# A mixture-of-experts layer regrouped: one pair of sequences dense, three routed together, stores from another queue

### What does this kernel compute?

```python
x = x + gated_delta_net(ln(x))      # 8 key heads, 16 value heads of 64, a recurrence over the 256 tokens of a sequence
# first layer of experts: T = 2048 tokens, D = 128, H = 176, E = 8, K = 2
scores = softmax(xf @ gate_w.T); idx = top_k(scores + gate_b, 2)
rw     = scores at idx, 0 elsewhere                      # (T, E)
h  = silu((xf @ w1[e] + b1[e]) * (xf @ w3[e] + b3[e]))   # every e
y  = sum_e rw[:, e] * (h_e @ w2[e] + b2[e])
x  = x + y + shared_expert(xf)                           # same form, always on
x  = x + attention_block(ln(x))     # 16 heads of 8, causal, rotary, then an MLP of 512
# second layer of experts: H = 128, F = 512, E = 8, K = 2, gelu, plus a shared expert and the input itself
x  = x + moe(ln(x))
```

### What does the change do?

The first layer's pair 0 is no longer routed: all eight experts are computed for all of its tokens (`up_first` for 14 tiles of 128 hidden columns, `down_first` for four chunks) and VectorE sums them with the routing weights (`merge_first`), most of it inside the last two iterations. Pairs 1, 2 and 3 of that layer form one group of 12 chunks and 31 tiles, all in the score slots of turn 0, each slot behind one of the six score units. Their rows are fetched pair by pair. The second layer's groups stay, with their slots moved: ten tiles of fifteen among the scores and five behind, all done within the turn. The blocks of four results are stored from ScalarE's DMA queue and no longer from SyncE's, which now only loads. At the end the combine of the third pair's second layer stands behind the last pair's tiles on VectorE, and its fetch behind the last scatter on GpSimd. Buffers, banks, constants and weight loads are laid out anew to fit this. The core of the diff, with the parts that follow from it cut:

```diff
-GROUPS = (("f", (0,)), ("f", (1,)), ("f", (2, 3)), ("m", (0,)), ("m", (1,)), ("m", (2,)), ("m", (3,)))
+GROUPS = (("f", (1, 2, 3)), ("m", (0,)), ("m", (1,)), ("m", (2,)), ("m", (3,)))
...
+FETCHES = tuple((g, p, k) for g, (_, pairs) in enumerate(GROUPS) for k, p in enumerate(pairs))
...
-TURN_GROUP = (2, 3, 4, 5)
-LAST_GROUP = 6
+LOGIT_BANK = (6, 7, 7, 7, 7)
+COUNT_BANK = (6, 7, 7, 7, 0)
+LAST_GROUP = 4
 SLOTS = (
-    {"u0": (0, 2), "u1": (2, 5), "u2": (5, 8), "u3": (8, 11), "u4": (11, 14), "u5": (14, 17), "proj": (17, 20), "mlp": (20, 23)},
-    {"u2": (0, 1), "u3": (1, 3), "u4": (3, 5), "u5": (5, 7), "proj": (7, 11), "mlp": (11, 15)},
-    {"u2": (0, 1), "u3": (1, 3), "u4": (3, 5), "u5": (5, 7), "proj": (7, 11), "mlp": (11, 15)},
-    {"u2": (0, 1), "u3": (1, 3), "u4": (3, 5), "u5": (5, 7), "proj": (7, 11), "mlp": (11, 15)},
+    {"u0": (0, 5), "u1": (5, 10), "u2": (10, 15), "u3": (15, 20), "u4": (20, 25), "u5": (25, 31)},
+    {"u1": (0, 2), "u2": (2, 4), "u3": (4, 6), "u4": (6, 8), "u5": (8, 10), "proj": (10, 13), "mlp": (13, 15)},
+    {"u1": (0, 2), "u2": (2, 4), "u3": (4, 6), "u4": (6, 8), "u5": (8, 10), "proj": (10, 13), "mlp": (13, 15)},
+    {"u1": (0, 2), "u2": (2, 4), "u3": (4, 6), "u4": (6, 8), "u5": (8, 10), "proj": (10, 13), "mlp": (13, 15)},
 )
+DONE_IN_SCORES = tuple(slots["u5"][1] for slots in SLOTS)
+DONE_IN_TURN = tuple(max(hi for _, hi in slots.values()) for slots in SLOTS)
+UP_ORDER = (*range(E, E + 4), *range(E), E + 4, E + 5)
...
             load_pair(PAIRS - 1)
-            blocks_of(0)
-            blocks_of(1)
-            for g in range(2, len(GROUPS)):
-                blocks_of(g)
-                if g > 3:
-                    final_rows(g - 4)
+            sp.dma_start(a_b2, t["a_b2"].partition_broadcast(P)).then_inc(s["w_c_in"], 16)
+            sp.dma_start(a_w1, t["a_w1"]).then_inc(s["w_c_in"], 16)
+            sp.dma_start(a_w2, t["a_w2"]).then_inc(s["w_c_in"], 16)
+            sp.dma_start(m_up, t["shared_up"][0, :, :]).then_inc(s["w_c_in"], 16)
+            sp.dma_start(m_down, t["shared_down"]).then_inc(s["w_c_in"], 16)
+            for g in range(len(GROUPS)):
+                if g >= 3:
+                    final_rows(g - 3)
+                for k in range(BLOCKS[g]):
+                    load_block(g, k)
+            final_rows(PAIRS - 2)
...
-            weights(0, W_RING, 10)
-            inverse_root("f", 2)
-            scatter(1, 0, CHUNKS[1])
-            weights(0, 10, 11)
             inverse_root("f", 3)
-            weights(0, 11, TILES[0])
-            weights(1, 0, W_RING)
-            fetch(0)
+            pool.wait_ge(s["x_updated"], CH * SEQS)
+            pool.memset(many["weight"][:, :, E:E + 1], 1.0)
             pool.memset(v_aug[:, :, :, AD:AV], 0.0).then_inc(s["v_pad"], 1)
             pool.wait_ge(s["v_pad"], 1)
             pool.memset(v_aug[:, :, :, AD:AD + 1], 1.0).then_inc(s["v_pad"], 1)
-            weights(1, W_RING, 8)
             for k, _ in A_NORMS:
                 inverse_root(k, 0)
-            weights(1, 8, TILES[1])
-            scatter(2, 0, CHUNKS[2])
-            weights(2, 0, W_RING)
-            fetch(1)
+            scatter(0)
+            weights(0, 0, 3)
+            pool.wait_ge(s["sent0"], 16 * SENT[0])
+            weights(0, 3, W_RING)
 
             def turn(i):
-                g = TURN_GROUP[i]
-                slots = SLOTS[i]
-                early = W_RING - LAG[GROUPS[g][0]]
-                in_scores, in_proj = min(slots["u5"][1] + early, TILES[g]), min(slots["proj"][1] + early, TILES[g])
-                weights(g, W_RING, in_scores)
+                early = W_RING - LAG[GROUPS[i][0]]
+                in_scores, in_turn = min(DONE_IN_SCORES[i] + early, TILES[i]), min(DONE_IN_TURN[i] + early, TILES[i])
+                weights(i, W_RING, in_scores)
+                if i == 0:
+                    fetch(0)
                 if i + 1 < PAIRS:
                     for k, _ in A_NORMS:
                         inverse_root(k, i + 1)
+                if i < 2:
+                    fetch(1 + i)
+                in_proj = min(SLOTS[i].get("proj", (0, DONE_IN_SCORES[i]))[1] + early, TILES[i])
                 inverse_root("n5", i)
-                weights(g, in_scores, in_proj)
+                weights(i, in_scores, in_proj)
                 inverse_root("n6", i)
-                weights(g, in_proj, TILES[g])
-                if i > 0:
-                    fetch(g)
-                scatter(3 + i, 0, G)
-                weights(3 + i, 0, W_RING)
-                if i == 0:
-                    fetch(g)
+                weights(i, in_proj, in_turn)
+                if 0 < i < PAIRS - 1:
+                    fetch(2 + i)
+                scatter(1 + i)
+                weights(i, in_turn, TILES[i])
+                weights(1 + i, 0, W_RING)
 
             for i in range(PAIRS):
                 turn(i)
+            fetch(PAIRS + 1)
             weights(LAST_GROUP, W_RING, TILES[LAST_GROUP])
-            fetch(LAST_GROUP)
+            fetch(PAIRS + 2)
...
             def made_of_tile(g, k):
 
                 j, b = TILE0[g] + k, BLOCK0[g] + k // 4
                 act.wait_ge(s["down_psum"], j + 1)
-                after(act, f"stored{b % 2}", 16 * (b // 2))
-                act.activation(y_ring[:, b % 2, k % 4, :], ps[:, tile_banks(g, j)[2], 0:P], ACT.Copy)\
-                    .then_inc(s["y_ready"], 1)
+                if k % 4 == 0:
+                    after(act, f"stored{b % 2}", 16 * (b // 2))
+                if k % 4 == 0 and k > 0:
+                    store_block(g, k // 4 - 1)
+                act.activation(y_ring[:, b % 2, k % 4, :], ps[:, tile_banks(j)[2], 0:P], ACT.Copy).then_inc(s["y_ready"], 1)
+                if k == TILES[g] - 1:
+                    store_block(g, k // 4)
+            def store_block(g, k):
+                b = BLOCK0[g] + k
+                lo, hi = 4 * k, min(4 * (k + 1), TILES[g])
+                act.wait_ge(s["y_ready"], TILE0[g] + hi)
+                act.dma_start(rows_of(made[g])[:, lo:hi, :], y_ring[:, b % 2, 0:hi - lo, :]).then_inc(s[f"stored{b % 2}"], 16)
 
...
+            def up_first(k):
+                if k >= 2:
+                    pe.wait_ge(s["sf_prod"], k - 1)
+                i = UP_ORDER[k]
+                for j, w in enumerate((w1, w3)):
+                    mm = pe.matmul(ps[:, first_bank(k) + j, :], w[:, i * P:(i + 1) * P], hT0, start=True, stop=True)
+                mm.then_inc(s["sf_up"], 1)
+            def down_first(c):
+                cs = slice(c * P, (c + 1) * P)
+                if c == 3:
+                    pe.wait_ge(s["merged"], 1)
+                for e in range(E):
+                    if c == 0 and e % 2 == 0:
+                        pe.wait_ge(s["sf_hid"], 3 + e // 2)
+                    o = ps[:, DOWN0[c] + e % 2, (e // 2) * P:(e // 2 + 1) * P]
+                    pe.matmul(o, hid0[:, e, cs], w2[:, e, :], start=True, stop=False)
+                    pe.matmul(o, hid0[:, E + e // 2, cs], w2r[:, e, :], start=False, stop=True)
+                if c == 0:
+                    pe.wait_ge(s["sf_hid"], UP0 // 2)
+                    pe.wait_ge(s["rwT_ready"], 1)
+                if c >= 2:
+                    pe.wait_ge(s["merged"], c - 1)
+                o = ps[:, 7 - c % 2, 0:P]
+                pe.matmul(o, hid0[:, E + 4, cs], w2[:, E, :], start=True, stop=False)
+                pe.matmul(o, hid0[:, E + 5, cs], w2r[:, E, :], start=False, stop=False)
+                pe.matmul(o, rwT[:, cs], b2[:, :], start=False, stop=True).then_inc(s["sf_down"], 1)
...
             turn_heads(SEQS - 1, 1, 0)
-            tiles(0, 5, 6)
+            up_first(12)
             turn_heads(SEQS - 1, 1, 1)
             project_out(SEQS - 1, SEQS, 1, False)
-            tiles(0, 6, 11)
+            up_first(13)
+            pe.wait_ge(s["x_updated"], CH * SEQS)
+            turn_f(1)
+            pe.wait_ge(s["rw_ready"], 1)
+            turn_weights(0, 6)
+            pe.wait_ge(s["sf_prod"], UP0)
             turn_f(2)
-            tiles(0, 11, TILES[0])
+            down_first(0)
+            down_first(1)
             turn_f(3)
-            tiles(1, 0, 2)
-            route_f(2)
-            tiles(1, 2, 6)
-            counts(2)
-            tiles(1, 6, TILES[1])
-            shared_up(2, 0, (5, 6), ())
-            shared_up(2, 1, (2, 7), (("base_added", 2), ("slots_ready", 3)))
-            turn_weights(2, 0, (("prod_done", TILE0[2]),))
-            shared_down(2, 1)
+            pe.wait_ge(s["f_hT"], PAIRS)
+            down_first(2)
+            down_first(3)
+            pe.wait_ge(s["merged"], 3)
+            route_f()
...
+            def merge_first(me, half):
+                rw = few["weight"]
+                chunks = range(CH * half, CH * (half + 1))
+                for c in chunks:
+                    dve.wait_ge(s["sf_down"], c + 1)
+                    me.did(dve.tensor_tensor(x_all[:, c, :], pair_in[:, c, :], ps[:, 7 - c % 2, 0:P], ALU.add))
 ```

(192 more changed lines are left out.)

588 lines of the change are left out of this document (298 added, 290 removed).

### Where does the old version spend its time?

The page is one execution under the profiler, slowest core; times in us unless marked ns, Lnnn a source line. Parts: engine busy times, 40 slices in busy tenths (PEclk is TensorE's granted clock), DMA queues, the critical chain, the costliest instruction groups (busy, mean ns, idle before and its releaser), DMA issues.

```text
span 1543.8 us, 28311 instructions
## 1 busy us (share of the span) xinstructions
PE 1187.1 (77%) x10951; PEld 914.2 (59%) x10983; DVE 917.4 (59%) x2516; ACT 669.8 (43%) x1450; POOL 542.1 (35%) x465
## 2 busy tenths in 40 slices
PE   4779898989989898986756477777687787778753
PEld 3456666666757576765646356555556556565553
DVE  6898989999999998762523434435342533522300
ACT  4655574747475656442223133354153243334311
POOL 4241614334351616143344272212612421511342
PEclk8778798999989898966967699699699889889977
DMA  2009600000000000002234332310512332241153
GB/s 79 14 2 177 206 11 2 11 1 5 8 2 11 3 8 2 28 2 63 70 103 132 91 122 87 99 41 24 180 29 82 106 96 68 82 143 47 57 184 108
DMA packets 89540, 99.75 MB, mean 65 GB/s; under 512 B 14983, under 2 KB 73104, under 8 KB 89280
## 3 DMA queue, kind: packets, MB, share of 16 engines
q0 software_dynamic: 17360, 59.46, 12.3%
q1 hardware_dynamic: 70448, 38.36, 9.3%
q10 hardware_dynamic: 1600, 0.12, 0.1%
HBM read 76.82 MB, written 28.20 MB: 68 GB/s over the span
## 4 chain that ended last, share of the span: by engine, by line
PE 40%; DVE 27%; issue 17%; ACT 6%; DMA 4%; POOL 3%; SPq 0%; ACTq 0%; POOLq 0%; DVEq 0%
PE ps L1693 7%; PE ps L1704 4%; DVE arena L2162 4%; DVE arena L2260 4%; DMA arena<-sent 3%; DVE arena L2263 3%; PE ps L1537 2%; PE ps L1937 2%; PE ps L1479 2%; PE ps L1550 2%; PE ps L1398 2%; DVE arena L2233 1%; PE ps L1381 1%; PE ps L1680 1%; DVE arena L2235 1%
## 5 line engine op out<-in xcount | busy, mean ns | idle before, releaser
L1693 PE MATMUL ps<-arena 128*128 128x128 f32 x904 | 154.0, 325 | 45.5 <-issue 23.7
L1693 PEld LDWEIGHTS ps<-arena 128*128 128x128 f32 x904 | 139.2, 235 | 56.0 <-issue 50.8
L2162 DVE SCALAR_TENSOR_TENSOR arena<-ps,conv_w,arena 128x255 f32<-128x255 f32 (+2 forms) x384 | 162.5, 475 | 10.0 <-ACT arena L894 5.3
L2472 DVE COPY arena<-ps 128x128 f32<-128x128 f32 x113 | 32.6, 289 | 179.7 <-PE ps L1680 165.7
L1704 PE MATMUL ps<-arena 128*128 128x128 f32 x692 | 113.1, 308 | 5.7 <-ACT arena L1068 5.7
L667 POOL TENSOR_TENSOR o_rstd<-ssq,half_power 128x16 f32<-128x16 f32 x16 | 47.1, 2942 | 194.3 <-DVE ssq L2301 194.3
L1680 PE MATMUL ps<-con,arena 128*128 128x128 f32 x113 | 38.9, 344 | 97.2 <-DMA arena<-sent 40.1
L1704 PEld LDWEIGHTS ps<-arena 128*128 128x128 f32 x692 | 102.6, 222 | 7.5 <-ACT arena L1057 4.8
L680 POOL TENSOR_SCALAR arena<-arena 32x1024 f32<-32x1024 f32 x32 | 88.5, 2765 | 51.2 <-DVE arena L2274 49.1
L1061 ACT ACTIVATE arena<-ps 128x512 f32<-128x512 f32 x60 | 35.8, 597 | 159.4 <-PE ps L1693 159.4
L2260 DVE TENSOR_TENSOR arena<-arena 128x30 f32<-128x30 f32 (+14 forms) x240 | 95.1, 396 | 7.3
(11 more groups left out here) (309 smaller groups left out, 3074.0 us busy)
## 6 DMA issues: line engine op xcount, KB each, us to landing
arena<-sent SPq DMA_DIRECT2D x23, 256.0 KB, 5.2
made<-arena SPq DMA_DIRECT2D x23, 256.0 KB, 3.0
sent<-nought SPq DMA_DIRECT2D x6, 960.0 KB, 10.3
table_m<-in_routed_up SPq DMA_DIRECT2D x1, 2048.0 KB, 13.0
table_m<-in_routed_down SPq DMA_DIRECT2D x1, 2048.0 KB, 17.4
table_f<-in_w SPq DMA_DIRECT2D x3, 512.0 KB, 10.4
sent<-nought SPq DMA_DIRECT2D x1, 1472.0 KB, 10.6
arena<-sent SPq DMA_DIRECT2D x7, 192.0 KB, 3.1
```

Source lines behind the costliest of these rows:

```text
L1693: mm = pe.matmul(ps[:, bank, i * P:(i + 1) * P], w[:, a:a + P], xT[:, j % XT_RING, :], start=True, stop=True)
L2162: ins = dve.scalar_tensor_tensor(conv_tile(f, m)[:, sh:SEQ], ps[:, PAIR_BANK[p], j * SEQ:(j + 1) * SEQ - sh], conv_w[:, m, TAPS - 1 - sh:T ...
```

### How long did it take before?

| | before |
|---|---|
| median of 3 runs | 1547.49 us (1539.01 to 1548.09) |
| profiled execution, own time | 1545.7 us |
| its span | 1543.8 us |
| TensorE busy with matmuls | 1187.1 us (77%) |
| VectorE busy | 917.4 us (59%) |
| ScalarE busy | 669.8 us (43%) |
| GpSimd busy | 542.1 us (35%) |
| mean granted clock of TensorE | 0.853 |

### Did it help?

Run time went down by 6.6%.

The changed kernel takes 1444.76 us (median of 4 runs, 1441.12 to 1451.0) against 1547.79 us for the kernel before: a ratio of 0.9345, 95% interval 0.9292 to 0.9398. The span of the profiled execution is 1448.9 us, 94.9 less than before.

What follows compares the result with a forecast made beforehand. No engine is full where the change acts; latency of successive tiles and DMA waits bounds it. Terms -66 - 17 - 18 - 10 + 23 + 15 + 10 gave -63, taken as -57 us: 1490 us, range 1455 to 1525.

Steps and rivals of the forecast that it cites:

- roughly one such wait goes in each turn and the tail: -15 to -20: Input-block loads queued behind stores wait about 4.6 us; stores elsewhere remove about one wait per turn and tail, summed as -18.
- the tail's -10: In the tail, the 13.7 us wait before the last tiles loses a fetch and a combine: -10 us.
- tiles -66: First layer's 53 tiles become 31; the 22 removed priced at about 3 us each, some running beside other work: -66 us.
- the hole -17: TensorE's 26.7 us chain wait, put down to two routers on VectorE, should go, but four up-steps enter there: -17 us.
- down products +23: Dense pair's 76 down products at 0.44 us, 33 us on the path, less 10 for pair 0's shared expert: +23 us.
- scatter +15: Scatter of 12 chunks, 24 writes taking 31 us before any tile, half covered by three pairs' shared experts: +15 us.
- the fetch of pair 1 +10: Fetch, combine and norms of pair 1 now stand behind the last of the 31 tiles: +10 us.
- The dense pair's up-steps: 14 up-steps at 2.1 us, about 30 us, mostly in waits of the last iteration; some expected to show.
- The strongest way to be slower: Up-steps lengthen the last iteration 30 us, scatter delays tiles 31 us, removed tiles mostly hidden: about 1565 us; slower chance 0.06.

### Why was the prediction wrong?

The direction held; the size was off by 46 us, and nearly all of that lies in the term for the stores and in the new slots, which had no term.

**The main cause of the outcome.** The 103 us have two parts that were measured apart. The regrouping with the dense pair and the reordered tail, with stores on SyncE's queue and the old slots, gives 38 us (1510.22 us, ratio 0.9759, 0.9678 to 0.9841). The stores and the slots without the regrouping give 47 us (1497.47 us, ratio 0.9686, 0.9649 to 0.9723), and on top of the regrouping 65. That 103 is 18 more than 38 and 47 together is within what the intervals leave open. So the larger part is stores and slots, and either by itself does more than half of it on top of the regrouping: the stores alone give 55 us (1510.22 to 1454.84), the slots alone 36 (1510.22 to 1474.42).

What the stores do is shown: input blocks no longer wait in program order behind stores of results. With the stores alone put back on SyncE's queue 30 us are lost, the 31 tiles of turn 0 take 103.5 us instead of 80.8, and TensorE stands 16.8 us among them for input blocks where it stood for none. With the loads moved one place ahead in that same queue all 30 us return (1445.07 us).

**The failed step: "roughly one such wait goes in each turn and the tail: -15 to -20".** This term is what moving the stores should save in waits for input blocks. With the tail's -10 it made -28 us for all that is not the regrouping. Measured from the regrouping alone, stores and slots are worth 65 us (1510.22 to 1444.76). Before the change TensorE waited for input blocks 13.2 us between the last iteration and turn 0, 12.3 us in turn 0 and 14.6 us behind it, 40 us in 11 waits; the prediction had looked at one of them and multiplied by turns instead of by blocks. With the regrouping alone there were 15 such waits, 55.6 us. Of these 15.9 us are the wait before the last group's first tile, behind its scatter, which the changed kernel has too. The others fell from 39.7 to 7.5 us. That is about half of the 65 us. Idle time of TensorE understates such a wait: with the regrouping alone, turn 1 has two loads on the chain of waits for 11 us, and TensorE idle for 5.3 us before their tiles.

```profile
1068.52 5.85 DMA arena<-sent
...
1121.30 5.13 DMA arena<-sent
```

How the 65 us divide beyond that is not shown. The new slots were not priced at all. In the old ones four tiles, one block, stand in a row behind the projection and four behind the MLP. With the stores put back alone, turns 1 to 3 do not lengthen; with the slots put back alone, by at most 7 us each; with both put back, by 12 to 14 each (135.6, 133.0 and 139.3 us against 123.4, 119.9 and 125.2). That a score unit between pairs of tiles gives a late load time to land is the reading that fits; it was not tried apart.

**The mechanism that the prediction named held, but another queue is not needed for it.** It said that loads queue behind stores and that another queue frees them. The Trainium skill says in "DMA: Bandwidth & Descriptors", section "Issuing engines are not separate DMA queues", that DMAs of all issuing engines run on the same 16 DMA engines, and that issuing from several saves only the sequencer's time to initiate them. The runs agree that the queue as such buys nothing: stores on SyncE's queue in a better order take 1445.07 us and stores on ScalarE's 1444.76. But in the worse order a place behind a store cost 30 us, since the store held the load until its own result was there.

**The sum for the regrouping came out, partly by luck.** Its terms, tiles -66, the hole -17, down products +23, scatter +15 and the fetch of pair 1 +10, make -35, or -45 with the tail's -10; the regrouping alone, with the reordered tail in it, measured -38 (25 to 50 us gained by the interval). Inside, the places differ. By the prediction's own prices the way to turn 0 should shorten by 84 us (30 tiles, the hole, the down products) and turn 0 grow by 49 (8 tiles, the scatter, pair 1's fetch). With the regrouping alone the way shortened by 116 us and turn 0 grew by 75: two errors, 32 and 26 us, that nearly cancel, which is luck.

- Twenty-two tiles at 3 us: a tile in an unbroken row costs 2.5 us (31 tiles by themselves in 78.0 us). The old way between the last iteration's end and turn 0 held some 24 tiles (22 begin in it, 26 end) and lasted 124.7 us: 5.2 us a tile, with the scatters, norms and routers between them counted in. TensorE was busy for 68.2 us of it, at a mean granted clock of 0.74. So one price of 3 us was too low there. In turn 0, where the tiles went, the time grew by 75 us while their blocks came late and by 53 with the stores moved.
- The "hole of 26.7 us in which TensorE waits", -17: misread in part. The chain ran through GpSimd there, whose first scatter waited 27.5 us for its slot numbers, with the last iteration's own work behind it in program order: TensorE's wait for that work was 9.3 us. The routers that the prediction put there do run then, on VectorE. TensorE was busy for 20.9 of 32 us (690 to 722), at a granted clock of 0.66; after the change, without that scatter, for 29.2 of the 30 us from 690.

```profile
717.38 1.15 POOL L699 DMA_INDIRECT sent<-h_f,slot_high  x1 [27.54 <-issue]
```

- Down products at 33 us: they took 20 us (763.3 to 783.3 us of the chain). The price of 0.44 us each was one line's busy time, 7.0 us, over its 16 products. But three lines alternate there, and their products overlap: in the kernel before they start 0.22 us apart and each is recorded for 0.39 us, at a granted clock of 0.94 (730 to 737 us).

```profile
732.59 0.39 PE L1671 MATMUL ps<-sw,arena 128*128 128x128 f32 x2
732.81 0.39 PE L1672 MATMUL ps<-b,rwT 128*128 128x128 f32 x2
733.03 0.39 PE L1670 MATMUL ps<-sw,arena 128*128 128x128 f32 x2
```

Taken together the three lines were busy for 13.2 us with 48 products, 0.27 us each, which gives 21 us for 76. In the changed kernel the clock still shows in them; lines from its chain:

```profile
763.78 0.22 PE ps L1694 x2
764.00 0.33 PE ps L1695 x2
764.33 0.43 PE ps L1694 x2
...
767.32 0.32 PE ps L1695 x2
767.64 0.22 PE ps L1694 x2
```

The same product takes 0.22 us where the granted clock was 1.00 (767.5 to 774 us) and 0.43 where it was 0.52 (764.2 to 767.5), the two levels of 2.4 and 1.2 GHz. Before it fell TensorE had stood idle for 2.4 us, up to 762.7; before it rose it had worked without a break since then. The Trainium skill says in "TensorE: Matmul & The Clock Gate", section "What's actually happening", that the throttled level is the default and that activity releases it. This trace agrees in the large: the granted clock was 0.71 in the broken row of tiles before the change (781 to 836 us) and 0.98 in the unbroken one after it (853 to 936 us).

- The dense pair's up-steps: hidden, as forecast in the main. TensorE was 97% busy from 690 to 720 us, and the last iteration ended 23 us earlier than before, not later.
- The tail, -10: with stores on SyncE and old slots the rest behind the last slot numbers took 84.3 us, 84.9 before. The reordered combine and fetch alone gave almost nothing; the 6 us came with stores and slots, which without any reordering made it 75.1 us. The 13.67 us priced there were mostly the scatter's end and the first block's load, which stay. TensorE's wait before the first of these tiles, before and after:

```profile
1479.32 0.45 PE L1680 MATMUL ps<-con,arena 128*128 128x128 f32 x1 [19.10 <-issue]
```

```profile
1387.40 0.48 PE L1757 MATMUL ps<-con,arena 128*128 128x128 f32 x1 [15.57 <-DMA arena<-sent]
```

**The strongest way to be slower** named the scatter before all tiles. It is there: the 31 tiles begin at 854 us, 59 us behind the first attention product. It did not decide, because the score units start only 57 us behind that product as well, after the shared experts of three pairs.

### What carries over to other kernels?

In a queue that carries both loads and stores, look at what each load stands behind: a store waits for a result, and a load behind it inherits that wait, even if its rows have long been written. Put loads as far ahead of the stores as the buffers allow, or issue them from another engine. Count such waits by blocks over the whole span before pricing them. Price work by the stretch it will stand in: a stretch broken by other work came to 5.2 us a tile, all in it counted, an unbroken row to 2.5 us. And where the products of several lines alternate, take the distance of their starts, not one line's busy time: 0.22 against 0.44 us here.

### What was not expected of the hardware?

One place in a queue's order was worth as much as a second queue: 29 us of 1474. Removing a wait did not always remove its time: in the kernel before with the new stores and slots alone, TensorE's waits for input blocks fell from 40.1 to 9.9 us, yet the stretch up to turn 0, which had 13.2 us of them, stayed at 905.6 us, as its waits for gathered weights rose from 7.0 to 16.6 us. And TensorE's busy time fell by only 27 us (1187.1 to 1160.1) while the span fell by 95: the share of busy time rose from 77 to 80%, the granted clock from 0.853 to 0.878.
